# Order of VectorE's three last products in each unit of a gated delta rule

## The edit

In VectorE's list `mT` moves from behind `acc1` to in front of it, and `att` from in front of `acc1` to behind it. No instruction is added or taken away, and every wait stays with its step.

```diff
                 "vector":
...
-                    "og1 tapV10+2 og0 xm4+1 tapV00+2 tapV11+2 tapV01+2 tapV12+2 xm5+1 acc0 tapV02+2 cur+5 att+2 acc1 mT+2 gcap+5",
+                    "og1 tapV10+2 og0 xm4+1 tapV00+2 tapV11+2 tapV01+2 tapV12+2 xm5+1 acc0 tapV02+2 cur+5 mT+2 acc1 att+2 gcap+5",
```

## The computation

```python
A = where(strict, -(k_beta @ k.T) * decay, 0)         # strict: i > j
attn = solve_triangular(eye - A, eye, lower=True)     # the inverse
v_c = attn @ v_beta
k_cumdecay = attn @ (k_beta * exp(g))
# per chunk
attn_i = where(lower, q_i @ k_i.T * d_i, 0)           # the output's weights
v_new = v_i - k_cumdecay @ state
o_i = q_i * exp(g_i) @ state + attn_i @ v_new
# then: normalise, gate with silu(z), multiply by w_out, add to x
```

## Where the time went without the edit

| what | before |
|---|---|
| median of 3 runs | 3451.68 us |
| profiled execution | 3447.02 us |
| its span | 3445.3 us |
| TensorE busy | 3238.4 us (94%) |
| VectorE busy | 2373.1 us (69%) |
| ScalarE busy | 1946.9 us (57%) |
| GpSimd busy | 2053.0 us (60%) |
| delta rule's stretch 868 to 2670 us: TensorE busy | 1772.28 of 1802.00 us |
| same stretch: granted TensorE clock | 0.99 of full speed |

### One profiled run, no edit

How to read it: one execution, slowest core, us unless ns; L and a number is a source line. 1 busy time by engine, 2 the same in 40 slices (tenths; PEclk the granted TensorE clock), 3 DMA queues, 4 the chain that set the end, 5 groups by cost and what they waited for, 6 DMA issues and landing times. The chain is left out here.

```text
span 3445.3 us, 96163 instructions
## 1 busy us (share of the span) xinstructions
PE 3238.4 (94%) x37252; PEld 2262.9 (66%) x37252; DVE 2373.1 (69%) x4720; ACT 1946.9 (57%) x5216; POOL 2053.0 (60%) x3021
## 2 busy tenths in 40 slices
PE   9999899888899999999999999999999799879998
PEld 6777566465677777777777777777776455546666
DVE  5555477445687878787878787787778588635445
ACT  1111266423577677767766676667776377635553
POOL 3333477643566666666666666666666457657765
PEclk9999899998899999999999999999999799989999
DMA  2000554200112111111111112111111356366667
GB/s 87 14 13 13 131 136 114 55 1 11 56 55 55 47 50 53 53 43 53 50 53 44 53 50 53 47 49 50 53 44 31 83 148 178 124 207 205 215 207 259
DMA packets 229547, 278.88 MB, mean 81 GB/s; under 512 B 58500, under 2 KB 187336, under 8 KB 224488
## 3 DMA queue, kind: packets, MB, share of 16 engines
q1 hardware_dynamic: 208604, 237.11, 24.7%
q0 software_dynamic: 18432, 34.96, 2.9%
q10 hardware_dynamic: 2060, 0.67, 0.1%
HBM read 162.39 MB, written 125.83 MB: 84 GB/s over the span
## 5 line engine op out<-in xcount | busy, mean ns | idle before, releaser
L2484 PE MATMUL head_ring<-gd_xT,gd_w_first 128*128 128x512 f32 x1016 | 504.8, 620 | 2.7 <-PEq L1963 2.7
L1693 POOL DMA_INDIRECT ytok<-exp_arena,exp_cur x256 | 251.0, 980 | 116.9 <-issue 73.6
L2798 DVE TENSOR_TENSOR head_Xs<-head_bx,gd_join 128x512 bf16<-128x512 f32 x320 | 220.0, 687 | 85.0 <-PE head_bx L2524 85.0
L1824 DVE SCALAR_TENSOR_TENSOR head_cb_V<-head_ring,gd_conv_taps,head_cb_V 128x504 f32<-128x504 f32 (+2 forms) x384 | 263.2, 728 | 4.8 <-ACT head_cb_V L2638 4.7
L2484 PEld LDWEIGHTS head_ring<-gd_xT,gd_w_first 128*128 128x128 f32 x1016 | 174.1, 191 | 140.0 <-issue 137.1
L2607 PE MATMUL head_by<-head_wo,head_ogT 128*128 128x256 f32 x1016 | 254.9, 394 | 6.7 <-DVE rows_xc L2831 0.2
L2493 PE MATMUL head_ring<-gd_w_first,gd_xT 128*128 128x256 f32 x1024 | 259.8, 397 | 0.0
L2493 PEld LDWEIGHTS head_ring<-gd_w_first,gd_xT 128*128 128x128 f32 x1024 | 186.7, 192 | 32.7 <-issue 0.5
L2607 PEld LDWEIGHTS head_by<-head_wo,head_ogT 128*128 128x128 f32 x1016 | 183.6, 190 | 37.1 <-DVE rows_xc L2831 13.7
L2679 ACT CAST head_Tt<-head_btt 128x512 bf16<-128x512 f32 x320 | 194.2, 607 | 17.4 <-PE head_btt L2532 16.0
L2699 ACT COPY head_U<-head_bu 128x512 f32<-128x512 f32 x256 | 137.4, 589 | 109.8 <-PE head_bu L2570 109.8
(11 more groups left out here) (419 smaller groups left out, 9315.7 us busy)
## 6 DMA issues: line engine op xcount, KB each, us to landing
xbuf<-head_blank SPq DMA_DIRECT2D x64, 552.0 KB
exp_arena<-xbuf SPq DMA_DIRECT2D x64, 552.0 KB, 5.1
ytok<-head_blank SPq DMA_DIRECT2D x64, 256.0 KB
hold_place<-scan SPq DMA_DIRECT2D x60, 256.0 KB, 4.6
moe_w<-moe_w SPq DMA_DIRECT2D x32, 384.0 KB, 3.2
hold_place<-qd SPq DMA_DIRECT2D x48, 192.0 KB
hold_place<-kd SPq DMA_DIRECT2D x48, 192.0 KB
gd_w_first<-gd_w SPq DMA_DIRECT2D x64, 128.0 KB, 2.9
```

The costliest lines, as they stand in the source:

```text
L1693: pool.indirect_dma_start(ytok, bass.IndirectOffsetOnAxis(ap=cur[i % AHEAD][s][:, b:b + 1], axis=0), y[i % RESULTS][s][:, b, :], None, bou ...
L1824: dve.scalar_tensor_tensor(out=out, in0=by_seq(b)[:, :, 0:SEQ - s], scalar=taps[:, TAP[f], KS - 1 - s:KS - s], in1=out, op0=ALU.mult, op1= ...
L2484: last = pe.matmul(b[:, :], w[:, c, FEAT[what]], xT[:, c, n % UNITS * N:n % UNITS * N + N], start=c == 0, stop=c == DC - 1)
L2798: dve.tensor_tensor((Ti if a == 0 else Xs)[:, :, :], bx[:, :].rearrange("p (q i) -> p q i", i=SEQ), join[:, a, :].unsqueeze(1).broadcast_t ...
```

## Measured

The edit cost 0.56% of the run time.

The changed kernel takes 3466.63 us (median of 10 runs, 3462.03 to 3470.7) against 3446.78 us before (10 runs, 3441.77 to 3453.71): ratio 1.0056, 95% interval 1.0045 to 1.0067. It is slower by about 20 us.

What follows compares the result with a forecast made beforehand. The prediction took TensorE to set the pace in the delta rule's 64 units. It added 16.5 us for the late transposes, less some 2 us for small gains elsewhere, to reach 3466 us, between 3453 and 3473.

Steps and rivals of the forecast that it cites:

- The forecast that the bank comes late: Units beginning a head: weights end at 1559.45, so the queries' transposes start 1.1 us late, 15 times: 16.5 us.
- little idle time to win this back: TensorE, units beginning a head: too little idle time to recover the transposes' 1.1 us delay.
- The forecast that the earlier product is worth nothing: Ordinary units: product moves about 1.6 us ahead, but TensorE's 0.39 us weight-load wait is hidden; gain 0 to 0.1 us.
- The strongest way to the other side: Weight load's wait not hidden: 0.39 us in 63 units, 24.6 us, outweighs 16.5; about 3444 us; chance of faster 0.07.
- small gains elsewhere: Outside the 15 late-bank waits: some 2 us saved in all, taken off the 16.5 us loss.

## Review

### Why the prediction was right in its cause and short in its sum

**The main cause.** The kernel is about 20 us slower because, in the 15 units that begin a later head, TensorE has to wait for a PSUM bank that VectorE releases 1.2 us later. The bank holds k k^T and k q^T side by side, and its next use, the transposes of the queries, waits for both products that VectorE makes from it. In these units GpSimd's factors come late, since GpSimd waits 2.14 us for the new head's exponentials from ScalarE. In the old order VectorE makes the output's weights as soon as the unmasked factor is there, in the time in which GpSimd still masks it. In the new order it sits idle for 2.67 us until the masked factor is there, and weights and accumulation, 0.60 us each, come behind it. Such a unit takes 29.56 us in place of 28.41 us; 15 times the difference is 17 us. With the old order put back in these 15 units alone the kernel took 3447.86 us, with the new order in these 15 alone 3462.45 us, against 3447.34 us before.

**The forecast that the bank comes late was right, and so was its size.** The prediction had the transposes 1.1 us late. From `klen` to the transposes it is 16.91 us before (1558.41 - 1541.50) and 18.04 us after (1556.33 - 1538.29): 1.13 us. It also said that TensorE has little idle time to win this back; the whole unit grew by 1.16 us, so none of it was won back.

**The forecast that the earlier product is worth nothing was right.** Before the change TensorE's weight load for the inversion waited for GpSimd in 61 of the 64 units, 0.39 us in the unit that the prediction read, up to 0.55 us in others and 1.87 us in the last, 28.9 us in all. The strongest way to the other side counted 0.39 us in each of 63 units, 24.6 us, as a possible gain; the wait was a little larger than that, and none of it was a gain. The prediction took it as hidden, since the matmuls ahead of it ran on past the load. After the change the wait for GpSimd is gone, but the first matmul of the inversion starts 1.83 us after the projection before it, where it was 1.82 us, and ordinary units still take 28.40 us. In the kernel before these 1.82 us are the same in units where the load waited 0.39 us and in units where it waited 0.53 us; this comparison of starts does not rest on the modelled ends of matmuls. With the order weights, product, accumulation, which has the product ahead of the accumulation without the late bank, the kernel took 3448.51 us: no gain. The Trainium skill, "TensorE: Matmul & The Clock Gate", section "The mechanism", says that TensorE pulls a weight load ahead of matmuls in flight when it goes to the background weight buffer. The trace agrees that a load passes matmuls in flight: it starts at 1501.35 and the projection's matmuls run from 1499.95 for 1.98 us, by their modelled end. Which buffer the load went to it does not show.

**The sum was too small.** The prediction added 16.5 us less 2 us for small gains elsewhere, 14.5 us, to a median of 3451.68 us. The unit steps give 17.4 us, and the timed runs 19.9 us (interval 15.5 to 23.1 us). The gains elsewhere, the term that failed, never showed: the ordinary units are the same to 0.01 us. That the forecast of 3466 us lies so near the measured 3466.63 us is luck: the first three runs of the kernel before had a median 4.9 us above that of ten, and this made up for a sum that was 5.4 us too small.

**The order matters by what stands behind the wait.** With product, weights, accumulation the kernel took 3455.21 us, 7.9 us more than before: the product still held VectorE up for 2.67 us, but the bank came free one operation sooner and the transposes waited 0.37 us in place of 0.97 us. I had expected 0.56 us in each of the 15 units and the trace has 0.75 us, since the matmuls that follow the transposes then waited for the accumulation, which reads the bank that they write.

What stays open is the 2.5 us between the unit steps (17.4 us) and the difference of the medians (19.9 us); it lies within the interval of the timed runs. In the stage's last window the transposes waited 3.04 us with the new order and 1.43 us before. Whether that reaches the time is not shown; the kernel with the old order in the 15 units alone has this wait too and was no slower than before, within 5.5 us.

### What to carry to other kernels

Before an operation is moved ahead on an in-order engine, look at the rare unit as well as the usual one: here the other 49 of 64 units ran as fast in either order, and the 15 whose input comes late set the price. Put the operation whose input is ready first, and the one that waits for the later input behind it, when a buffer is released only after both. And a wait in front of a weight load was no loss here, since the matmuls ahead of it were still running; look at when the next matmul starts.

### What was not expected of the hardware

GpSimd's step behind the product (`less`, L2938) became faster without being touched: in the ordinary unit it took 1.79 us before and 1.27 us after. Before, it started while VectorE's `gcap` (L1819) was running, which reads two operands from SBUF. After, it starts beside the accumulation and the weights, which read one from PSUM, and it is the next step, `minus`, that starts while `gcap` is running. The timeline of the kernel before:

```profile
1500.73 0.81 DVE L1819 TENSOR_TENSOR hold_place<-hold_place,gd_cap 128x640 f32<-128x640 f32 x1
...
1500.89 1.79 POOL L2938 TENSOR_TENSOR head_less<-gd_eye,head_mT 128x512 f32<-128x512 f32 x1 [1.20 <-DVE head_mT L2774]
```

And the changed kernel:

```profile
1496.45 1.27 POOL L2938 TENSOR_TENSOR head_less<-gd_eye,head_mT 128x512 f32<-128x512 f32 x1
...
1497.52 0.88 DVE L1819 TENSOR_TENSOR hold_place<-hold_place,gd_cap 128x640 f32<-128x640 f32 x1
1497.80 2.35 POOL L2944 TENSOR_TENSOR head_minus<-head_less,head_half 128x1024 bf16<-128x1024 f32 x1
```

`minus` took 1.89 us before and takes 2.35 us now, so the 0.52 us that the one wins the other nearly loses (0.46 us). The Trainium skill, "Advanced Engine Details and Errata", section "DVE Details", says that one of VectorE's two ports is shared with GpSimd; the trace agrees, for `less` and `minus` were slow only where they started while `gcap` was running: `less` in 45 of 64 units before (1.78 us or more, else 1.27) and in none after, `minus` in none before and in 45 after (2.35 us or more, else 1.89). Where `less` had started first, as in the rows above, it kept its 1.27 us, and `gcap` took 0.88 us in place of 0.81, and in its 128x768 form mostly 1.53 us in place of 0.95. It changes nothing in the time here: with the new order in all but the 15 units the kernel took 3447.86 us.
